# Routing the last sequence four expert tiles earlier, with a first tile list from six sequences instead of seven

### What does this kernel compute?

```python
def reference(x, wq, wk, wv, wo, gate_w, w1, w3, w2, sw1, sw3, sw2):
    # x: (8, 256, 256); 16 heads of 128; 8 experts of width 176, top 2; shared width 352
    x = x + attention(layernorm(x), wq, wk, wv, wo)      # causal, with rope
    h = layernorm(x).reshape(-1, 256)                    # 2048 tokens
    logits = h @ gate_w.T
    scores = softmax(logits)
    topk_w, topk_idx = top_k(scores, 2)
    topk_w = topk_w / sum(topk_w)
    y_all = (silu(h @ w1[e]) * (h @ w3[e])) @ w2[e]      # for every expert e
    y = sum(y_all[topk_idx, token] * topk_w)             # two experts of each token
    shared = silu(h @ sw1) * (h @ sw3) @ sw2
    return x + (y + shared).reshape(x.shape)
```

### What was edited?

The first tile list is made from six sequences (17 tiles), two heads earlier, in three parts rather than four, and the late list has 22 tiles. The loads of the first tiles wait for the scatters of six sequences. The last sequence's row transposes come at tile 0 and not 2, its logits at tile 1 and not 3, its ranks at tile 5 and not 9, with what follows them moved likewise; the order of GpSimd's scatters between is changed. In the last heads the shared expert's `up_s(1, 0)` and `silu_s(0)` come a head earlier, and `turn_s(1)` ahead of the last head's attention product.

```diff
--- before.py
+++ after.py
@@ -46,12 +46,11 @@
 
 S1 = 3
 
-SEQS = 7
+SEQS = 6
 NF = (TOP * SEQS * S - E * (P - 1) + P - 1) // P
 NL = NJ - NF
-NM = max(NF, NL)
-
-TURN, GATE, RANK = 2, 3, 9
+
+TURN, GATE, RANK = 0, 1, 5
 
 BY_POOL = 12
 XSLOTS = 4
@@ -61,7 +60,7 @@
 RAW = 1
 
 RW = D + 1
-DCONST = E * E + 16 + 2 * NM + E
+DCONST = E * E + 16 + 2 * NL + E
 
 
 def build(nc, x, wq, wk, wv, wo, gate_w, w1, w3, w2, sw1, sw3, sw2, cos_t, sin_t, mask_t, ident_t,
@@ -184,7 +183,7 @@
         first_tiles = work[:, 1024 - 2 * NF:1024].bitcast(I32).rearrange("p (a j) -> p a j", a=2)
         late_tiles = mask[:, D - 2 * NL:D].bitcast(I32).rearrange("p (a j) -> p a j", a=2)
         assert DCONST <= D - 2 * NL
-        plan_room = (xn[:, :, :].rearrange("p t d -> p (t d)"), work[:, 1024:1728])
+        plan_room = (xn[:, :, :].rearrange("p t d -> p (t d)")[:, 0:3 * ST * E * E], work[:, 1024:1728])
 
         xs_d = nc.dram_tensor("rows_by_expert", (XROWS, RW), F32, kind="Internal").ap()
 
@@ -740,12 +739,13 @@
                             up_s(0, 0)
                         if h == 13:
                             up_s(0, 1)
+                            up_s(1, 0)
                         if h == 14:
-                            up_s(1, 0)
                             turn_s(0)
                             up_s(1, 1)
                         if h == 15:
                             up_s(2, 0)
+                            turn_s(1)
                     if h == 11 and b is not LAST:
                         pe.wait_ge(rope_mul, j0 + 15)
                         transpose_xn(b + 1)
@@ -771,7 +771,6 @@
                             wait_pieces(pe, (14, 22, 30, 32)[h // 4])
                         output((h - 1) % N)
                 if b is LAST:
-                    turn_s(1)
                     pe.wait_ge(o_lo, j0 + N)
                     output(N - 1)
 
@@ -1100,20 +1099,21 @@
                         if h == 9:
                             norm_x(b + 1)
                     else:
+                        if h == 9:
+                            plan_tiles(0, 0)
+                        if h == 10:
+                            plan_tiles(0, 1)
                         if h == 11:
                             rows_low(0)
-                            plan_tiles(0, 0)
                         if h == 12:
                             rows_low(1)
-                            plan_tiles(0, 1)
                         if h == 13:
-                            plan_tiles(0, 2)
-                            plan_tiles(0, 3)
                             mult_s(0)
                         if h == 14:
                             rows_low(2)
                             mult_s(1)
                             low_s(0)
+                            plan_tiles(0, 2)
                     for n in split_now(b, h):
                         if lo_by(n) == 0:
                             split_lo(n)
@@ -1240,8 +1240,8 @@
                 upto = consts[:, 0:E * E].rearrange("p (i j) -> p i j", i=E)
                 steps = consts[:, E * E:E * E + 16]
                 tile_n = consts[:, E * E + 16:E * E + 16 + n]
-                tile_r = consts[:, E * E + 16 + NM:E * E + 16 + NM + n]
-                first_row = consts[:, E * E + 16 + 2 * NM:DCONST]
+                tile_r = consts[:, E * E + 16 + NL:E * E + 16 + NL + n]
+                first_row = consts[:, E * E + 16 + 2 * NL:DCONST]
                 past = room[:, 0:n * E].rearrange("p (j e) -> p j e", j=n)
                 held = room[:, n * E:2 * n * E].rearrange("p (j e) -> p j e", j=n)
                 over = room[:, 0:16 * E].rearrange("p (e k) -> p e k", e=E)
@@ -1284,7 +1284,6 @@
                     nc.vector.tensor_reduce(tile_x, past, AX.X, ALU.add)
                     step(nc.vector.tensor_tensor(held, past, (skip if late else tiles)[:, None, :].to_broadcast([P, n, E]),
                                                  ALU.mult))
-                if part == 3:
                     step(nc.vector.tensor_reduce(tile_d, held, AX.X, ALU.add))
                     if late:
                         step(nc.vector.tensor_scalar(tile_d, tile_d, taken[:, 0:1], 1.0, ALU.subtract, ALU.mult))
@@ -1368,16 +1367,16 @@
                     low_e(j - 1)
                 if j >= 2:
                     result(j - 2)
-                if j == GATE + 1:
+                if j == 2:
                     compare(B)
-                if j == GATE + 3:
+                if j == 3:
                     rows_rank(B)
                 if j == RANK:
                     places(B, 1)
                 if j == RANK + 1:
                     reduce_both(B)
-                if j in range(RANK + 1, RANK + 5):
-                    plan_tiles(1, j - RANK - 1)
+                if j in range(RANK + 2, RANK + 5):
+                    plan_tiles(1, j - RANK - 2)
                 if j == NF:
                     dve.wait_ge(th_done, 1)
                     nc.vector.tensor_scalar(wtop[:, 0, :], th, 0.5, 0.5, ALU.mult, ALU.add)
@@ -1468,9 +1467,9 @@
                         if h == 11:
                             rows_high(0)
                         if h == 12:
+                            silu_s(0)
                             rows_high(1)
                         if h == 13:
-                            silu_s(0)
                             rows_high(2)
                         if h == 14:
                             silu_s(1)
@@ -1602,7 +1601,7 @@
                     logits(B, 1)
                 if j == 3:
                     copy_rows()
-                if j == RANK + 6:
+                if j == RANK + 4:
                     act.wait_ge(routed, B * RP)
                     nc.scalar.activation(th, gaps[:, :], ACT.Tanh, scale=0.5).then_inc(th_done, 1)
 
@@ -1789,26 +1788,24 @@
                 op = nc.gpsimd.tensor_scalar(rows[:, :, D].bitcast(I32), own[:, :], float(c), 1.0, ALU.add, ALU.mult)
             op.then_inc(own_done, 1)
             store_turned(B, LAST)
-            results_out(0)
-            results_out(1)
             later_first(B)
             sooner_first(B)
+            results_out(0)
+            choose(B)
+            results_out(1)
             results_out(2)
+            weigh(B)
             results_out(3)
-            results_out(4)
-            choose(B)
-            for j in range(5, RANK - 1):
-                results_out(j)
-            weigh(B)
-            results_out(RANK - 1)
             address(B, LAST)
             pool.wait_ge(twin_done, 1)
             pool.wait_ge(own_done, 3 * B - 2)
             pool.wait_ge(routed, B * RP - 1)
-            for n in range(TOP * ST):
-                send((xn2, twin)[n // ST][:, n % ST, :], n // ST, n % ST)
-                results_out(RANK + n)
-            for j in range(RANK + TOP * ST, NJ):
+            for t in range(ST):
+                send(xn2[:, t, :], 0, t)
+            results_out(4)
+            for t in range(ST):
+                send(twin[:, t, :], 1, t)
+            for j in range(5, NJ):
                 results_out(j)
             for t in range(BY_POOL):
                 pool.wait_ge(scaled_done, t + 1)
@@ -1840,8 +1837,8 @@
         "own_t": (TOP * np.arange(S).reshape(ST, P).T).astype(np.float32),
         "route_t": every(np.concatenate([np.tril(np.ones((E, E)), -1).ravel(), np.triu(np.ones((E, E)), 1).ravel(),
                                          (np.arange(TOP)[:, None] - np.arange(E)).ravel()])),
-        "plan_t": every(np.concatenate([np.tril(np.ones((E, E))).ravel(), np.arange(16) * P, np.arange(NM),
-                                        np.arange(NM) * P, np.arange(E) * REGION])),
+        "plan_t": every(np.concatenate([np.tril(np.ones((E, E))).ravel(), np.arange(16) * P, np.arange(NL),
+                                        np.arange(NL) * P, np.arange(E) * REGION])),
         "zero_t": np.concatenate([np.zeros((E * (S + P), D), np.float32),
                                   (PAIRS + np.arange(E * (S + P))).astype(np.int32).view(np.float32)[:, None]], axis=1),
     }
```

### What does the profiler show before the change?

How to read it: one execution, slowest core, us unless ns; L and a number is a source line. 1 busy time by engine, 2 the same in 40 slices (tenths; PEclk the granted TensorE clock), 3 DMA queues, 4 the chain that set the end, 5 groups by cost and what they waited for, 6 DMA issues and landing times.

```text
span 754.1 us, 16244 instructions
## 1 busy us (share of the span) xinstructions
PE 721.8 (96%) x5403; PEld 682.9 (91%) x5403; DVE 641.8 (85%) x1826; ACT 535.6 (71%) x1683; POOL 513.2 (68%) x536
## 2 busy tenths in 40 slices
PE   5899999999999999999999999999999798899998
PEld 4787999999999999999999999999999787689898
DVE  6898889988998989898989988999889757688667
ACT  5788777777777777778777777777777735466474
POOL 5778567777778777877787777777766515544363
PEclk9999999999999999999999999999999999999999
DMA  6545203331322133213312330213444533334371
GB/s 205 147 159 147 100 22 112 117 112 36 118 105 101 37 128 118 80 59 133 131 45 75 134 104 22 83 51 114 183 178 163 199 102 106 112 127 125 124 277 64
DMA packets 49483, 85.90 MB, mean 114 GB/s; under 512 B 8440, under 2 KB 40152, under 8 KB 47800
## 3 DMA queue, kind: packets, MB, share of 16 engines
q1 hardware_dynamic: 45352, 73.44, 29.1%
q0 software_dynamic: 4048, 11.42, 4.2%
HBM read 60.12 MB, written 44.59 MB: 139 GB/s over the span
## 4 chain that ended last, share of the span: by engine, by line
PE 80%; DVE 9%; ACT 4%; POOL 3%; issue 2%; DMA 1%; SPq 0%; another core or an unknown queue 0%; POOLq 0%; DVEq 0%; ACTq 0%
PE bank L642 62%; PE bank L682 5%; PE bank L675 3%; PE bank L691 3%; DVE work L1018 2%; POOL work L473 1%; PE bank L896 1%; PE bank L867 1%; PE bank L898 1%; DVE work L1011 1%; PE bank L886 1%; ACT work L1433 1%; PE bank L790 1%; DVE w_lo L985 1%; PE bank L835 1%
## 5 line engine op out<-in xcount | busy, mean ns | idle before, releaser
L1639 POOL TENSOR_TENSOR qkt_lo<-work,qkt_hi 128x512 fp32r<-128x512 f32 x128 | 166.2, 1298 | 84.1 <-ACT qkt_hi L1426 84.0
L473 POOL TENSOR_TENSOR work<-work 128x512 f32<-128x512 f32 x127 | 165.4, 1303 | 47.1 <-DVE work L1018 44.1
L1018 DVE TENSOR_TENSOR work<-bank,sinn 64x512 f32<-64x512 f32 x256 | 176.2, 688 | 3.4
L642 PE MATMUL bank<-xnt_hi,w_lo 128*128 128x256 f32 x512 | 146.4, 286 | 2.3 <-DVE xnt_lo L1049 2.3
L1426 ACT CAST qkt_hi<-work 128x512 fp32r<-128x512 f32 x128 | 79.6, 622 | 96.3 <-POOL work L473 94.6
L642 PE MATMUL bank<-xnt_lo,w_hi 128*128 128x256 f32 x512 | 145.9, 285 | 0.0
L642 PE MATMUL bank<-xnt_hi,w_hi 128*128 128x256 f32 x512 | 145.8, 285 | 0.0
L1433 ACT ACTIVATE work<-work,bias 128x128 f32<-128x128 f32 (+1 forms) x256 | 112.6, 441 | 0.0
L1011 DVE TENSOR_TENSOR work<-bank,cosn 128x512 f32<-128x512 f32 x128 | 87.9, 687 | 18.6 <-PE bank L642 18.2
L642 PEld LDWEIGHTS bank<-xnt_hi,w_lo 128*128 128x128 f32 x512 | 98.8, 193 | 3.1 <-DVE xnt_lo L1049 3.1
L642 PEld LDWEIGHTS bank<-xnt_lo,w_hi 128*128 128x128 f32 x512 | 99.2, 194 | 0.0
(11 more groups left out here) (182 smaller groups left out, 2140.0 us busy)
## 6 DMA issues: line engine op xcount, KB each, us to landing
rows_by_expert<-in_zero_t SPq DMA_DIRECT2D x17, 1028.0 KB
weights_split<-stage SPq DMA_DIRECT2D x40, 176.0 KB
w_lo<-weights_split SPq DMA_DIRECT2D x4, 1408.0 KB
stage<-rows_by_expert SPq DMA_DIRECT2D x39, 128.5 KB
w_lo<-results_by_token SPq DMA_DIRECT2D x16, 256.0 KB, 4.8
w_hi<-weights_split SPq DMA_DIRECT2D x2, 1536.0 KB
stage<-in_L_ffn_w SPq DMA_DIRECT2D x32, 88.0 KB
weights_split<-stage SPq DMA_DIRECT2D x20, 128.0 KB
```

Of the source, the lines that this page charges most:

```text
L473: eng.tensor_tensor(roped[:, a], rope_cos[:, a], rope_sin[:, a], ALU.add).then_inc(rope_add, 1)
L642: mm = pe.matmul(out, lhs[a], rhs[b], start=start and n == 0, stop=stop and n == 2, skip_group_check=more)
L1018: op = nc.vector.tensor_tensor(rope_sin[lo:lo + 64, a], p_qk[a][hi:hi + 64, :, :], sn, ALU.mult)
L1639: nc.gpsimd.tensor_tensor(qkt[a][1][:, :, :], roped[:, a], qkt[a][0][:, :, :], ALU.subtract).then_inc(qkt_lo, 1)
```

### How fast was the old version?

| what | value |
|---|---|
| median of 3 runs | 755.49 us (754.96 to 756.12) |
| the profiled execution: time, span | 756.12 us, 754.1 us |
| TensorE busy over the span | 721.8 us (96%) |
| VectorE, ScalarE, GpSimd busy | 641.8 us, 535.6 us, 513.2 us |
| TensorE busy in 585 to 590, 590 to 595, 595 to 600, 600 to 605 us | 5.00, 4.07, 3.21, 3.89 us |
| granted TensorE clock in the same stretches | 1.00, 1.00, 1.00, 0.66 |
| TensorE busy in 620 to 630, 630 to 640, 640 to 650, 650 to 660, 670 to 680 us | 9.46, 8.61, 9.05, 6.93, 10.00 us |

### What was predicted before the run?

TensorE was taken to bound the attention heads, and a chain hopping between engines to bound where the change acts. Heads -0.4 us and tiles +0.7 us summed to +0.3 us, giving 755.8 us, range 751.0 to 760.0.

### Faster or slower?

Slower: a run takes 0.64% more time than it did.

| | before | after |
|---|---|---|
| median | 755.32 us (754.96 to 756.12, 4 runs) | 759.75 us (759.2 to 760.19, 4 runs) |
| ratio, 95% interval | | 1.0064 (1.0047 to 1.0082) |
| span of the profiled execution | 754.1 us | 758.5 us |
| table loads of ScalarE, head 12 to the first expert tile | 1 | 3 |
| head 7's copy `pt_late` to the first tile's Silu | 568.10 to 617.08, 48.98 us | 568.17 to 619.85, 51.68 us |

A forecast was written before the change was run, and what follows sets the result against it.

The forecast's parts named there:

- Two more table loads, 2.6 us: Last heads, ScalarE: a Silu ahead of the last Exp adds two function table loads of 1.28 us, 2.6 us more.
- The 2.0 us wait for the first Silu is removed: Last heads, TensorE: calling the first shared Silu and its up projection a head earlier removes one wait, -2.0 us.
- Moving the tile list off the last heads, -1.0 us: Last heads, VectorE: moving the tile list out takes pieces of 0.30 us off the chain, about 1 us in all.
- The tiles, +0.7 us: First twenty expert tiles: routing work moves four tiles earlier but none is removed, late list grows to 22; +0.7 us.
- The sum: Heads -2.0 + 2.6 - 1.0 = -0.4 us; with +0.7 us in the tiles, +0.3 us overall.
- The direction with the largest chance, slower: Whole kernel: slower had chance 0.43, against faster 0.41 and same 0.16.

### Why was the prediction wrong?

The main cause of the slowdown is that a Silu was put ahead of the last head's Exp. ScalarE then loads its function table three times between the last heads and not once, at 1.28 us each, on the chain that bounds these heads. That move alone, made on the kernel before, gave a ratio of 1.0052 (1.0034 to 1.0069), about 3.9 us; the whole change gave 1.0064 (1.0047 to 1.0082). With the change whole but this one Silu made a copy, which needs no table, the ratio was 1.0020 (1.0007 to 1.0032). The heads below are measured from head 7's copy `pt_late` to the first expert tile's Silu: 48.98 us before, 51.68 after.

- **Two more table loads, 2.6 us.** Right in kind and number: the trace after has three loads of 1.28 us. Without the two added ones the heads fell from 51.68 to 48.49 us, 3.2 us. But 0.8 of these are TensorE's clock, which was at half for 3.4 us in the one trace and at full speed in the other, so some 2.4 us are left for the loads, near the forecast.
- **The 2.0 us wait for the first Silu is removed.** This is the step that failed. The wait went, and I credited it whole; it was worth 0.4 us. TensorE waited instead 1.3 us for the second shared Silu, behind the third load, and 1.9 us for the product of the first, which stood in VectorE's queue behind a step of the head that the table load for Exp had held up; its waits between 590 and 612 us grew from 4.0 to 6.5 us in all. Nor do the loads explain it: of the changed kernel with one load and the clock at full speed there are two traces, 48.49 us with the early instruction a copy and 48.91 with the first Silu in its old head. In the first of them the one load stands ahead of the second Silu, and TensorE waits 1.3 us there: the wait had moved on by one Silu.
- **Moving the tile list off the last heads, -1.0 us.** Wrong too. The list was put two heads earlier into VectorE's queue, which in 580 to 590 us was busy for 9.0 of 10 us before and for 9.6 after; by head 12 the changed kernel was 1.7 us late with or without the early Silu. Without the early Silu 1.5 us came back between the copies of heads 12 and 14, which is what the forecast had seen, and 1.2 us were lost again behind the last head's copy, where the list's last part now stands. The sum was zero all the same, 48.91 against 48.98 us, because 1.6 us came from the clock: between the copies of the last two heads, 4.10 us at full speed against 5.68 with a stretch at half. So at equal clock the list's move cost some 1.5 us, an estimate from these two traces; whether it is also what kept the clock up isn't shown.
- **The tiles, +0.7 us.** The two profiled executions differ by 1.7 us there (86.77 and 88.45). But the routing's move alone took 0.9998 (0.9987 to 1.0009) of the time before, so it costs 0.7 us at most and perhaps nothing. Moving the work four tiles forward moved its stalls with it: 3.0 us more were lost ahead of tile 7, 1.0 us less behind tile 18.
- **The sum.** Against the forecast of -2.0 for the wait, +2.6 for the loads and -1.0 for the list, the heads of the traces have -0.4, +3.2 and -0.1, the clock included: +2.7 and not -0.4. The range from 751.0 to 760.0 us held, just, with 759.75. The direction with the largest chance, slower, held by luck: the forecast had the heads gain and the tiles lose more, where the heads lost. Its time, 0.3 us over before, was too low by some 4 us.
- **What stays open.** Without the table swap the change is still 0.5 to 2.4 us over before by its interval. The list's move, with its estimated 1.5 us, fits that, but no run moved the list alone. The two profiled executions are also single ones: where the clock falls differs from one to the next, and so do the heads, by about a microsecond.

### What carries over to other kernels?

Count ScalarE's table switches over the whole order before a function is moved: a Silu one head earlier crossed one Exp, and two switches more came on a path that no engine could hide. A wait that a move removes is only a gain when the next link of the chain can start earlier as well; follow what the freed result feeds, through the queues of the other engines, before it is credited. The Trainium skill, page "ScalarE: Activation LUTs", section "Rules for kernel authors", has the rule to do all of one table set before switching; the runs agree, at 3.2 us for two switches, 0.8 of them by the clock. And before the lengths of two single traces are subtracted, compare the granted clock along them.

### What was not expected of the hardware?

A Silu can start far later than the matmuls that it reads. In the kernel after, tile 10's `up_e` starts on TensorE at 644.39 us, its last matmul ends at 645.62, and the Silu that reads it starts at 651.18, 6.8 us after the first, where tile 23 has 1.24 us (677.49 and 678.73). ScalarE is idle for most of that time, and the profile has no releaser that explains it: the Silu's row names the line of these matmuls, which had long ended. Its timeline:

```profile
646.09 0.37 ACT L1540 COPY v_late<-bank 128x256 f32<-128x256 f32 x1 [1.83 <-remote]
646.36 0.22 ACT L1606 ACTIVATE xn<-gaps 128x16 f32<-128x16 f32 x1
648.26 0.37 ACT L1525 CAST qkt_hi<-bank 128x256 fp32r<-128x256 f32 x1 [1.68 <-issue]
651.18 0.32 ACT L1529 ACTIVATE work<-bank 128x176 f32<-128x176 f32 x1 [2.55 <-PE bank L641]
```

It is no accident of one execution: in all six profiled kernels with the routing moved the Silus of tiles 9 and 10 stand 7.98 to 8.06 us apart, and in the two without it 3.99 and 4.00. GpSimd issues scatters of 0.96 us with 0.30 us between them from 642.15 to 649.50 us; that it is their doing is a guess which no run here tests, and whether TensorE signals late or ScalarE is held up by something else is open.

The granted clock falls to 1.2 GHz for some microseconds behind a stretch in which TensorE waited much, but not behind each: after the change it was 0.66 in 650 to 660 us, behind 2.7 idle microseconds of ten, and before it stayed at 1.00 behind 3.1. Of 16 executions of the kernel before, timed together, the fastest execution had a mean clock of 1.000 and took 753.62 us, the slowest 0.995 and 758.23. A trace of one execution therefore shows a microsecond or two in the tiles that the times of many do not.
